# Two attentions whose row maxima are computed a head ahead: ten free units per head, or one unbroken stream

### What is the reference?

```python
# layer 0, self-attention (2048 keys, causal)
q = rms_norm(q); k = rms_norm(k)            # then rotary, gain, keys repeated over heads
scores = jnp.einsum('bhqd,bhkd->bhqk', q, k) * scale
scores = jnp.where(causal, scores, jnp.finfo(scores.dtype).min)
attn = jax.nn.softmax(scores, axis=-1)
y = jnp.einsum('bhqk,bhkd->bhqd', attn, v)
...
# layer 1, cross-attention (1601 keys, masked keys)
scores = jnp.einsum('bhqd,bhkd->bhqk', q, k) / jnp.sqrt(jnp.float32(HD))
scores = jnp.where(mask, -jnp.inf, scores)
probs = jax.nn.softmax(scores, axis=-1)
ctx = jnp.einsum('bhqk,bhkd->bhqd', probs, v)
```

### Which lines change?

The plan now gives each head's maxima to all units, by width, as one stream that starts 13 units before the end of the head two earlier and ends 14 units before the head that needs it. A maximum in the last 13 units of head h belongs to head h + 2, one in the other units to head h + 1. The part of head 1's maxima that would fall before the first head is computed ahead of the first scores. The matmul engine and the vector engine follow the same list.

```diff
     after = [[] for _ in units]
-    hi_u = n_units - 10
-    share = np.cumsum([0] + [QC - lo + 64 for _, _, lo in units[:hi_u]])
+    lead = n_units - 13
+    turn = list(range(lead, n_units)) + list(range(lead))
+    share = np.cumsum([0] + [QC - units[u][2] + 64 for u in turn])
     cost = np.cumsum([0] + [w + 64 for _, _, w in maxima])
     for m in range(n_max):
-        after[int(np.searchsorted(share, cost[m] * share[-1] / cost[-1], side="right")) - 1].append(m)
+        u = turn[int(np.searchsorted(share, cost[m] * share[-1] / cost[-1], side="right")) - 1]
+        after[u].append((2 if u >= lead else 1, m))
+    ahead = [m for u in range(lead, n_units) for _, m in after[u]]
...
                 for m in range(M):
                     maxima(m, 0)
+                for m in A["ahead"]:
+                    maxima(m, 1)
                 scores(0, 0)
                 for h in range(H):
                     for u in range(U):
...
-                        if h < H - 1:
-                            for m in A["after"][u]:
-                                maxima(m, h + 1)
+                        for ahead, m in A["after"][u]:
+                            if h + ahead < H:
+                                maxima(m, h + ahead)
```

More of the change, by code:

```diff
@@ L67, in attention_plan @@
     after = [[] for _ in units]
-    hi_u = n_units - 10
-    share = np.cumsum([0] + [QC - lo + 64 for _, _, lo in units[:hi_u]])
+    lead = n_units - 13
+    turn = list(range(lead, n_units)) + list(range(lead))
+    share = np.cumsum([0] + [QC - units[u][2] + 64 for u in turn])
     cost = np.cumsum([0] + [w + 64 for _, _, w in maxima])
     for m in range(n_max):
-        after[int(np.searchsorted(share, cost[m] * share[-1] / cost[-1], side="right")) - 1].append(m)
+        u = turn[int(np.searchsorted(share, cost[m] * share[-1] / cost[-1], side="right")) - 1]
+        after[u].append((2 if u >= lead else 1, m))
+    ahead = [m for u in range(lead, n_units) for _, m in after[u]]
     last = [4 * c + b if causal else tiles - 1 for c in range(NC) for b in range(4)]
     return dict(causal=causal, keys=keys, tiles=tiles, units=units, maxima=maxima, n_max=n_max, n_units=n_units,
-                after=after, last=last, items=n_max * H)
+                after=after, ahead=ahead, last=last, items=n_max * H)
 A0 = attention_plan(True, S)
```

### What did one profiled run look like?

One profiled execution on the slowest core, in us unless ns is written; L12 is line 12 of the kernel. 1 busy time (PEld: TensorE's weight loads), 2 busy tenths in 40 slices (PEclk: granted clock), 3 DMA queues, 4 the chain that ended last, 5 costly groups with the idle time before them and its releaser, 6 DMA issues.

```text
span 2293.5 us, 67209 instructions
## 1 busy us (share of the span) xinstructions
PE 1907.5 (83%) x30476; PEld 1171.3 (51%) x30476; DVE 1462.0 (64%) x2013; ACT 1052.5 (46%) x1856; POOL 66.1 (3%) x43
## 2 busy tenths in 40 slices
PE   2258888888859999799999977699999999993696
PEld 1225555555426666455445434255555555551696
DVE  5757777777455555322213545788888787866697
ACT  3416666666722222211100013277777777783342
POOL 1000000000000000000230020000000000000000
PEclk8559999999969999899999998699999999996898
DMA  3021111111011111200000001001010101010000
GB/s 124 1 43 31 31 30 28 27 27 30 3 70 44 57 57 43 83 0 0 0 0 1 0 1 23 17 16 28 16 28 16 28 15 28 16 49 1 1 0 37
DMA packets 24042, 60.33 MB, mean 26 GB/s; under 512 B 13416, under 2 KB 13928, under 8 KB 22888
## 3 DMA queue, kind: packets, MB, share of 16 engines
q1 hardware_dynamic: 23784, 56.38, 10.2%
HBM read 29.99 MB, written 2.10 MB: 14 GB/s over the span
## 4 chain that ended last, share of the span: by engine, by line
PE 60%; DVE 25%; ACT 6%; issue 3%; DMA 2%; SPq 2%; DVEq 1%; POOL 0%; ACTq 0%
DVE mxp L1372 14%; PE ps L469 11%; PE ps L490 7%; PE ps L506 6%; ACT arena L1000 4%; PE ps L603 4%; PE ps L625 4%; PE ps L921 4%; PE ps L658 4%; PE ps L797 2%; PE ps L734 2%; PE ps L699 2%; PE ps L708 2%; PE ps L666 2%; SPq L347 2%
## 5 line engine op out<-in xcount | busy, mean ns | idle before, releaser
L1372 DVE TENSOR_REDUCE mxp<-ps 128x1 f32<-128x1024 f32 (+4 forms) x896 | 817.1, 953 | 229.8 <-PE ps L469 110.2
L1000 ACT ACTIVATE arena<-ps 128x512 f32<-128x512 f32 x1472 | 789.7, 568 | 366.0 <-PE ps L490 238.3
L490 PE MATMUL ps<-arena 99*32 99x512 bf16 (+3 forms) x5888 | 556.8, 369 | 37.0 <-DMA arena<-arena 27.0
L506 PE MATMUL ps<-arena 128*32 128x128 f32 (+3 forms) x11776 | 555.8, 265 | 0.1
L469 PE MATMUL ps<-arena 97*32 97x512 bf16 (+4 forms) x6656 | 462.0, 352 | 99.4 <-DVE mxp L1372 84.7
L506 PEld LDWEIGHTS ps<-arena 128*32 128x32 f32 x11776 | 314.5, 110 | 168.8 <-ACT arena L1000 0.8
L469 PEld LDWEIGHTS ps<-arena 97*32 97x32 bf16 x6656 | 149.9, 97 | 246.9 <-DVE mxp L1372 174.3
L490 PEld LDWEIGHTS ps<-arena 99*32 99x32 bf16 x5888 | 153.2, 94 | 120.4 <-ACT arena L1000 49.2
L603 PE MATMUL ps<-arena 128*128 128x512 f32 (+1 forms) x256 | 92.1, 512 | 7.8 <-DVE X L1471 5.8
L625 PE MATMUL ps<-arena 128*128 128x256 f32 (+1 forms) x416 | 92.7, 380 | 1.6 <-ACT arena L1069 1.6
L921 PE MATMUL ps<-arena 128*128 128x128 f32 x768 | 91.9, 277 | 0.1
(11 more groups left out here) (209 smaller groups left out, 1905.4 us busy)
## 6 DMA issues: line engine op xcount, KB each, us to landing
arena<-arena SPq DMA_DIRECT2D x288, 64.0 KB, 2.4
arena<-in_mask SPq DMA_DIRECT2D x16, 800.5 KB, 4.3
arena<-arena SPq DMA_DIRECT2D x96, 52.0 KB, 2.2
arena<-in_w_lin SPq DMA_DIRECT2D x1, 4096.0 KB, 12.3
arena<-in_w_ff SPq DMA_DIRECT2D x1, 2304.0 KB, 8.6
X<-in_x SPq DMA_DIRECT2D x1, 2048.0 KB, 7.8
arena<-arena SPq DMA_DIRECT2D x128, 2.0 KB
out_x<-X SPq DMA_DIRECT2D x1, 2048.0 KB, 6.3
```

Source lines behind the costliest of these rows:

```text
L490: last = pe.matmul(o[G * g:G * g + G, lo:QC], KT[h % NB][0:KROWS, P * j + G * g:P * j + G * g + G], QT[h % NB][0:KROWS, c * QC + lo:c * QC ...
L506: last = pe.matmul(o[G * g:G * g + G, P * c + G * b0:P * c + P], V[h % 2][:, j, :], Pr[u % 4].rearrange("p (b g i) -> p b g i", b=4, g=4)[ ...
L1000: act.activation(Pr[u % 4][:, lo:QC], SU[u % 2][:, lo:QC], ACT.Exp, scale=A["scale"]).then_inc(A["pr"], 1)
L1372: dve.tensor_reduce(mxp[:, t, a0 // 1024:a0 // 1024 + 1], o[:, 0:w], AX.X, ALU.max).then_inc(RW.free, 1)
```

### What were the times without the change?

| | us |
|---|---|
| time, median of 3 | 2296.51 |
| the profiled execution's own time | 2295.32 |
| its span in the trace | 2293.5 |
| matmul engine (PE) busy | 1907.5 (83%) |
| weight loads (PEld) busy | 1171.3 (51%) |
| vector engine (DVE) busy | 1462.0 (64%) |
| scalar engine (ACT) busy | 1052.5 (46%) |
| reductions of the maxima, L1372 on DVE, 896 of them | 817.1 |
| exponentials, L1000 on ACT, 1472 of them | 789.7 |
| matmuls of scores (L490), values (L506), maxima (L469) | 556.8, 555.8, 462.0 |

### Faster or slower?

The edit saved 3.3% of the run time.

The changed kernel takes 2219.79 us, the median of four runs (2217.61 to 2225.95), against 2295.98 us for the kernel before, the median of four too: a ratio of 0.967, with a 95% interval of 0.9647 to 0.9692. Instructions, bytes and work are the same.

A forecast was written before the change was run, and what follows sets the result against it. The prediction took the vector engine's maxima stream, blocking the in-order matmul engine for part of each head, as the bound. 2296.5 - 49 (second attention) - 40 (first) + 8 (prologues) = 2215 us, range 2190 to 2252.

The forecast's parts named there:

- The second attention: Second 16-head attention: matmul and vector needs overlap, heads fall from 38.83 to about 35.3 us, saving 49 us.
- The first attention: First 16-head attention: heads fall from 29.84 to 27 us, 2.8 x 14, saving 40 us.
- The sum: Whole kernel: both attentions' savings less the longer prologues give 2215 us; chance of faster 0.94.
- The prologue: Before each attention's first scores: a quarter of head 1's maxima run there, costing about 4 us, 8 in all.
- The strongest way to slower: Both attentions: spread maxima delay scores, exponentials starve, heads gain nothing, longer prologue remains: about 2304 us; slower 0.03.

### Why was the prediction right, and one term too large?

**The cause.** The kernel became 76 us faster mainly because the ten units of each head that had no maxima are filled. In those units the vector engine stood still, 5.2 us of a 38.8 us head, and in the others it held up the matmul engine. With the maxima earlier still but ten units left free, the kernel took 2283.5 us, 12.4 us less than before; filling them as well brought it to 2219.8 us. Some 7 of these last 64 us are a shorter start, as fewer maxima stand ahead of the first scores. Per head the shares are plain: heads of the second attention went from 38.83 to 38.29 us by the earlier maxima and to 35.16 us by the filled units, those of the first from 29.84 to 29.20 and to 28.10 us. So about four fifths are the free units, and one fifth is that the row maxima have landed when a head's first scores want them.

**The second attention: right.** The forecast was that the matmul engine's need (33.8 us a head) and the vector engine's (33.6 us) would overlap if the maxima were spread evenly, and that heads would take 35.3 us. They take 35.16 us, and the attention gave 50.5 us where 45 were forecast (49 less a longer prologue). The 33.6 us were all of the head outside the long idle; the vector engine is busy for 32.2 us of it. The matmul engine, busy for 34.45 of 35.20 us, is the one that now sets the pace.

**The first attention: the term that was mis-sized.** The prediction forecast heads of 27 us, down from 29.84, and 40 us from them, 36 with the longer prologue taken off. The heads take 28.10 us, 1.74 us less: 22.6 us over thirteen full heads. The head before the last, in which the stream runs out, gave another 4.3 us, and the first output step comes 1.7 us later; so the attention ended 25.3 us earlier. For this attention no need per engine had been added up, and no row gave the 27 us. Here units and maxima have uneven widths, and a plan by width puts maxima of 128, 256 and 384 columns into one unit, just as the vector engine does its row-maximum step, the short instructions that finish a head's maxima; the matmul engine waits there for 0.34 and 0.71 us. With three narrow maxima moved one unit later each, the second wait fell to 0.27 us, the heads to 27.66 us and the kernel to 2213.2 us. Other waits of 0.2 to 0.3 us are left in each head, after the vector engine's output step and where diagonal units make the exponentials late; these were read from the trace, and what removing them gives was not tried.

**The sum: in part luck.** The first attention gave 10.7 us less than forecast and the second 5.5 us more. As the two misses pull against each other, the time came out at 2219.8 us, 5 us from the forecast.

**The prologue: near.** The maxima of the second head that now come before the first scores were forecast to cost 4 us in each attention. They were taken to be a quarter of the head's; in the first attention they are ten of 24 and a third of the columns. Still its first scores start at 159.5 us, not 156.6: 2.9 us later (3.4 us in the second attention, counted from the first head's row-maximum step), because these maxima run partly under the wait for the first head's maxima to land.

**The strongest way to slower did not come.** Evenly spread maxima do not starve the exponentials: over a head of the second attention the scalar engine is busy for 29.0 of 35.2 us now, and for 29.6 of 38.8 us before.

**What was not seen.** The two halves of the change do not add up. Starting the stream 13 units earlier, with ten units still free, gives 12.4 us. The unbroken stream without that head start, with its last maximum only two or three units before the next head, takes 2407.5 us, 111 us more than before: the matmul engine then waits 4.88 us at a head's start for the row maxima to land, and its granted clock is 0.50 for 3.8 us after it. Together they give 76 us less.

### What carries over to other kernels?

When two engines that feed each other are each idle for a part of the period, add up each one's need per period, and compare the larger sum with the period: the difference is the most that an even spread can win, here 38.8 less 33.8 us, of which 3.7 came. An idle stretch may be there for something to land, so the producer has to start earlier before the stretch is filled. With tiles of uneven width, look at which of them a plan by width puts next to a longer step of the consumer.

### What did the runs show of the hardware?

Where the maxima were spread without a break but not started earlier, the matmul engine's wait of 4.88 us at a head's start cost more than its length. Right after it the matmul engine's granted clock was 0.50, which is 1.2 of 2.4 GHz, and groups of four matmuls of 512 columns stood 0.43 us apart instead of 0.22 until 3.8 us later. In the kernel before, with waits of 0.53 and 0.88 us at the same place, the granted clock over the heads that held them was 1.00. The Trainium skill, page "TensorE: Matmul & The Clock Gate", section on the HAM clock gate, says that half rate is the state at rest and that activity lifts it; this trace agrees, with 0.50 behind the gap and 1.00 once the matmuls had run again.
